# Four graph layers in one kernel: the second layer's message products in three bfloat16 parts, with the weights split on GpSimd

**Profiler page.** One profiled execution on the slowest core, in us unless ns is written; L12 is line 12 of the kernel. 1 busy time (PEld: TensorE's weight loads), 2 busy tenths in 40 slices (PEclk: granted clock), 3 DMA queues, 4 the chain that ended last, 5 costly groups with the idle time before them and its releaser, 6 DMA issues.

```text
span 973.0 us, 9230 instructions
## 1 busy us (share of the span) xinstructions
PE 724.8 (74%) x3247; PEld 364.3 (37%) x3247; DVE 561.8 (58%) x905; ACT 392.6 (40%) x620; POOL 115.4 (12%) x135
## 2 busy tenths in 40 slices
PE   4649948994971137999996163784799999899894
PEld 4534423331441122444444033331344444354352
DVE  3891057996124566888886877797455445420403
ACT  5870040000011117777773472704466566500404
POOL 0000000001777200000001003435000000000000
PEclk9898968997985558999998575798799999989998
DMA  7769500001111000000000013951000000295001
GB/s 267 304 250 417 206 0 0 1 0 49 51 50 49 19 8 1 1 1 0 1 1 0 1 45 122 417 210 30 1 1 1 1 0 1 114 423 197 1 1 44
DMA packets 22751, 79.86 MB, mean 82 GB/s; under 512 B 2992, under 2 KB 12208, under 8 KB 14512
## 3 DMA queue, kind: packets, MB, share of 16 engines
q1 hardware_dynamic: 17840, 57.22, 15.2%
q0 software_dynamic: 4864, 22.03, 6.3%
HBM read 58.26 MB, written 20.97 MB: 81 GB/s over the span
## 4 chain that ended last, share of the span: by engine, by line
PE 53%; DVE 21%; POOL 7%; ACT 6%; issue 5%; DMA 1%; DVEq 0%; SPq 0%; ACTq 0%; POOLq 0%
PE PS L460 13%; PE PS L794 8%; DVE arena L1153 7%; POOL arena L392 7%; PE PS L810 6%; PE PS L666 5%; ACT arena L851 5%; PE PS L640 4%; PE PS L539 3%; PE PS L655 2%; DVE arena L1230 2%; DVE arena L1229 2%; DVE arena L1159 2%; PE PS L499 2%; PE PS L488 1%
## 5 line engine op out<-in xcount | busy, mean ns | idle before, releaser
L460 PE MATMUL PS<-AT,arena 128*128 128x512 bf16 x768 | 172.3, 388 | 27.7 <-DVE arena L1153 27.7
L851 ACT ACTIVATE arena<-PS 128x1024 f32<-128x1024 f32 (+4 forms) x73 | 65.5, 917 | 308.4 <-PE PS L460 107.8
L851 ACT ACTIVATE arena<-arena 128x1024 f32<-128x1024 f32 (+17 forms) x130 | 124.9, 961 | 123.3 <-DVE arena L1156 90.6
L460 PEld LDWEIGHTS PS<-AT,arena 128*128 128x128 bf16 x768 | 76.5, 100 | 122.4 <-issue 31.4
L392 POOL DMA_INDIRECT arena<-scaled_features,arena x64 | 64.7, 1011 | 254.8 <-DMA scaled_features<-arena 235.6
L794 PE MATMUL PS<-AT,arena 128*128 x372 | 87.1, 384 | 0.0
L851 ACT ACTIVATE arena<-arena,S 128x128 f32<-128x128 f32 (+1 forms) x106 | 72.6, 686 | 21.9 <-DVE S L1156 17.7
L1159 DVE SCALAR_TENSOR_TENSOR arena<-arena 128x1024 f32<-128x1024 f32 (+3 forms) x48 | 58.7, 1223 | 28.8 <-ACT arena L851 28.5
L1153 DVE TENSOR_TENSOR arena<-PS,arena 128x1024 f32<-128x1024 f32 (+8 forms) x46 | 58.0, 1267 | 28.8 <-ACT arena L851 14.1
L1153 DVE TENSOR_TENSOR arena<-arena 128x512 f32<-128x512 f32 (+7 forms) x28 | 32.8, 1182 | 64.8 <-DMA arena<-scaled_features,arena 62.6
L539 PE MATMUL PS<-arena 128*128 128x512 f32 x128 | 60.6, 617 | 11.3 <-DVE arena L1153 9.4
(11 more groups left out here) (203 smaller groups left out, 958.7 us busy)
## 6 DMA issues: line engine op xcount, KB each, us to landing
arena<-in_adj_dram SPq DMA_DIRECT2D x16, 1024.0 KB, 8.3
adjacency_transposed<-AT SPq DMA_DIRECT2D x16, 1024.0 KB, 15.7
AT<-adjacency_transposed SPq DMA_DIRECT2D x16, 1024.0 KB, 20.2
scaled_features<-arena SPq DMA_DIRECT2D x1, 1024.0 KB, 5.1
arena<-scaled_features,arena POOLq DMA_INDIRECT x64, 2.5
features<-XC SPq DMA_DIRECT2D x1, 1024.0 KB, 6.3
weighted_features<-arena SPq DMA_DIRECT2D x1, 1024.0 KB, 37.3
out_dram<-XC SPq DMA_DIRECT2D x4, 256.0 KB, 2.3
```

The lines of the kernel that those rows point to most:

```text
L460: ins = nc.tensor.matmul(ACC[:, bank(n)], lhs[:, k, :], src[:, k, bank(n)], start=first and lhs is XSh and src is ATh, stop=last and lhs i ...
L851: return nc.scalar.activation(out_, in_, func, **kw)
```

**Starting point.**

- median of 3 runs: 975.17 us
- profiled execution: 974.76 us, span 973.0 us
- PE busy: 724.8 us, 74% of the span, 3247 instructions
- DVE busy: 561.8 us, 58%
- ACT busy: 392.6 us, 40%
- POOL busy: 115.4 us, 12%, 135 instructions
- share of the chain that ended last, L666 (messages): 6%
- the same, L640 (distances): 4%

**Task.**

```python
x_tan = _logmap0(x, c)
x_loc = _logmap(x[:, None, :], x[None, :, :], c)       # 2048 x 2048 x 128
left, right = x_tan @ att_w[:d], x_tan @ att_w[d:]
att = jax.nn.sigmoid(left[:, None] + right[None, :] + att_b) * adj
support_t = jnp.einsum('ij,ijd->id', att, x_loc)
out = _proj(_expmap(x, support_t, c), c)
```

**Modification.** The features and the weights are each split into a bfloat16 high part and a bfloat16 remainder, and the message product becomes three bfloat16 products. VectorE splits the features once, ahead of the loop. GpSimd splits the weights of each unit: a copy to bfloat16, then a subtraction. The messages of a unit are issued one unit later than before. `fM` has two buffers instead of three, which makes room for two buffers of each part, and ScalarE writes a buffer again once GpSimd has made its low part.

```diff
-        fM = [at(40, U), at(44, U), at(56, U)]
+        fM = [at(40, U), at(44, U)]
+        XMDh, XMDl = tiles(at(8, N, BF16)), tiles(at(12, N, BF16))
+        fMh, fMl = [at(56, U, BF16), at(58, U, BF16)], [at(60, U, BF16), at(62, U, BF16)]
...
+            with pool.Else():
+                pool.wait_ge(*reached("message_features"))
+                for u in range(H * T):
+                    pool.wait_ge(s_fm, u + 1)
+                    if u >= 2:
+                        pool.wait_ge(s_fmm, u - 1)
+                    nc.gpsimd.tensor_copy(fMh[u % 2], fM[u % 2]).then_inc(s_mh, 1)
+                    pool.wait_ge(s_mh, u + 1)
+                    nc.gpsimd.tensor_tensor(fMl[u % 2], fM[u % 2], fMh[u % 2], ALU.subtract).then_inc(s_ml, 1)
...
                 def far_messages(u):
                     ih, j = divmod(u, T)
-                    pe.wait_ge(s_fm, u + 1)
+                    pe.wait_ge(s_ml, u + 1)
                     if u == T:
                         pe.wait_ge(*reached("far_sums0"))
-                    for n in range(UB):
-                        c = slice(n * BANK, (n + 1) * BANK)
-                        ins = nc.tensor.matmul(ACC[:, c], XMD[:, j, :], fM[u % 3][:, c], start=j == 0, stop=j == T - 1)
+                    for lhs, part in ((XMDh, fMh), (XMDl, fMh), (XMDh, fMl)):
+                        for n in range(UB):
+                            c = slice(n * BANK, (n + 1) * BANK)
+                            ins = nc.tensor.matmul(ACC[:, c], lhs[:, j, :], part[u % 2][:, c],
+                                                   start=j == 0 and lhs is XMDh and part is fMh,
+                                                   stop=j == T - 1 and part is fMl)
                     ins.then_inc(s_fmm, 1)
...
-                    if u >= 1:
-                        far_messages(u - 1)
+                    if u >= 2:
+                        far_messages(u - 2)
                     if u + 1 < H * T:
                         adjacency_unit(u + 1)
+                far_messages(H * T - 2)
                 far_messages(H * T - 1)
...
-                    if u >= 3:
-                        act.wait_ge(s_fmm, u - 2)
-                    f(fM[u % 3], WRK[:, (u % 2) * U:(u % 2) * U + U], ACT.Square, scale=-2.0,
+                    if u >= 2:
+                        act.wait_ge(s_ml, u - 1)
+                    f(fM[u % 2], WRK[:, (u % 2) * U:(u % 2) * U + U], ACT.Square, scale=-2.0,
...
-                tt(XMD, XM, bc("cd"), ALU.add).then_inc(raises("message_features"), 1)
+                far_link(tt(XM, XM, bc("cd"), ALU.add))
+                nc.vector.tensor_copy(XMDh, XM).then_inc(raises("message_features_high"), 1)
+                dve.wait_ge(*reached("message_features_high"))
+                tt(XMDl, XM, XMDh, ALU.subtract).then_inc(raises("message_features"), 1)
...
-                    m, v = fM[u % 3], fV[u % 3]
+                    m, v = fM[u % 2], fV[u % 3]
```

More of the change, by code:

```diff
@@ L67 @@
     "far_vector": ["scaled", "far_diagonal", "left_diagonal", "far_biases", "scaled_T_low", "alpha_low",
-        "source_row_low", "message_features", "far_tangent"],
+        "source_row_low", "message_features_high", "message_features", "far_tangent"],
 }
@@ L176, in gnn_stack_program @@
         TN = tiles(at(48, N))
-        XMD = tiles(at(8, N))
         ELR = at(16, N)
@@ L262, in gnn_stack_program @@
         s_fm, s_fmm = sem("far_message_weight_ready"), sem("far_messages_asummed")
+        s_mh, s_ml = sem("far_message_weight_high_ready"), sem("far_message_weight_low_ready")
         s_path = sem("pool_knows_path")
```

**Outcome.** The kernel now needs 3.2% more time.

The changed kernel takes 1005.27 us (median of 4 runs, 1000.91 to 1010.24) against 974.83 us (973.73 to 975.18) for the kernel before on the same chip: ratio 1.0316, 95% interval 1.0261 to 1.037. It is slower by 30.4 us, and its runs scatter over 9.3 us where those of before scatter over 1.5 us. The profiled execution took 1010.24 us, with a span of 1008.5 us: it was the slowest of the four, 35.5 us longer than the profiled execution of the kernel before (974.76 us), so sums of terms read from the two traces are to be held against 35.5 and not against 30.4. In the kernel before, the message products (L666) had 5.3% of the chain that ended last, not 6%.

What follows compares the result with a forecast made beforehand. The prediction took GpSimd's split, closed over two weight buffers and excluding VectorE's first product, to bound the loop: +17 us there and +9 outside the rounds, total +26, so 1000 us, range 978 to 1025.

Steps and rivals of the forecast that it cites:

- the hold-up: VectorE's first product per unit, reading two SBUF tensors, and GpSimd's split exclude one another: about 4.85 us a unit, +17 us.
- the likely side: Whole kernel: slower after the change, chance 0.86, at 1000 us.
- the turn: Between the two halves of the loop: one unit later, +2 us.
- TensorE's saving: Message products: six bfloat16 products replace four float32 passes, worth 0.43 x 32 = 14 us if nothing else binds.
- TensorE's unit: Message loop: TensorE's time per unit falls from 4.31 to 3.87 us.
- The copy: GpSimd's cast of a unit's weights to bfloat16, 1024 elements: estimated 1.05 us.
- the subtraction: GpSimd's low part of a unit's weights, reading two tensors: estimated 1.05 to 2.1 us.
- The round without hold-up: Split, square, VectorE's operations and handovers over two weight buffers: 8.5 us per two units, 4.2 each, a gain of 0.1.
- the price of a unit: Message loop with the exclusion: about 4.85 us a unit against 4.31, 0.54 x 32 = +17 us.
- The two further VectorE passes over the features: Ahead of the loop: two more VectorE passes over 2048 elements of features, up to +4 us.
- The end of the loop: After the last unit: the last split delays the last messages, 3.15 - 0.43 = +3 us.
- the other side: Subtraction costs 1.05 us, nothing is blocked, TensorE's 3.87 us holds: -14 + 7 gives 968 us; faster had chance 0.10.

**Why the prediction was right, and where it was off.**

**The main cause.** The kernel is 30.4 us slower because the split of the message weights on GpSimd stands in a closed round over two buffers (copy, subtraction, square of the unit after next, three VectorE operations), and because GpSimd's operations and VectorE's first product, which reads two tensors from SBUF, hold each other up inside that round. With both taken away, a third weight buffer and that product reading PSUM, the kernel took 972.55 us against 973.81 before and ran at TensorE's 3.89 us a unit. (With the product reading PSUM the sigmoid is left out of the weights; this shows the cause and gives no usable kernel.) Taking away only the hold-up gave 983.43 us, only the two-buffer limit 981.82 us. The two gains, about 22 and 23 us, do not add up: with the hold-up gone the round still takes 8.36 us for two units; with a third buffer GpSimd is busy nearly all the time, 4.20 us a unit, 1.0 of it waiting.

**Right: the likely side and its reason.** The prediction said 1000 us, range 978 to 1025, slower at 0.86; 1005.27 was measured. Its sum was short: it forecast +26 us, and the same terms, read from the two traces, make +35.0 (3.6 ahead of the loop, 23.1 in the ordinary units, 2.5 at the turn between the two halves of the loop, 5.8 at the end). That fits the 35.5 us between the two profiled executions; the 30.4 us between the medians is less because the changed kernel's profiled execution was the slowest of its four. The idea that TensorE's saving would be covered by the split of the weights was right. With only 16 columns split in nearly all units the kernel took 975.02 us, so neither the bfloat16 products nor the later messages explain the loss.

**Right: the sizes of the single steps.** TensorE's unit was forecast at 3.87 us and came to 3.89 once nothing else bound. The copy was put at 1.05 us and took 1.04 undisturbed; the subtraction at up to 2.1 and took 2.13. The round without hold-up was put at 4.2 us a unit; 4.18 was measured with the product reading PSUM.

**Right, but only supposed: the hold-up.** It was inferred from one cast of 16 columns that took 1.02 us, with VectorE as a guess. The operation that ran beside that cast in the kernel before is another kind than the one the prediction applied it to:

```profile
568.68 1.26 DVE L1156 TENSOR_SCALAR arena<-arena,S 128x1920 bf16<-128x1920 f32 x1
```

It reads one large tensor from SBUF, and the cast (568.99 us, 1.02 long) ends within 0.1 us of it. That fits VectorE as the cause, but it shows nothing of operations with two SBUF tensors, so this step of the inference was lucky. The size of the hold-up on such a cast was read rightly: in the kernel that splits 16 columns, a copy of 128x16 with no VectorE product beside it took 0.20 us. The trace of the changed kernel shows the hold-up in both directions: the product grows from 1.22 to 1.52 or 3.03 us, the subtraction from 2.13 to 2.99, the copy from 1.04 to 1.96, while the two VectorE operations with one operand in PSUM keep 1.22 and 1.28 us. With the product reading PSUM no operation of the three is stretched. The Trainium skill, "SBUF — State Buffer", section "Who interferes with whom", says that a VectorE instruction with two SBUF inputs contends with a GpSimd instruction that reads SBUF, and that issue order decides which one blocks; the trace agrees: with the subtraction first it takes its 2.13 us and the product 3.03; with the product first the subtraction takes 2.99.

**Off: the price of a unit.** The prediction expected that the hold-up gives one steady pattern of 4.85 us a unit against 4.31, +17 us over 32 units. There are two, 4.75 and 5.53 us, depending on which operation comes first, and the mean over the ordinary units (all but the one at the turn) is 4.97. The old mean was also not 4.31 but 4.20, since the first units after the start and after the turn ran at 3.7 to 3.8. The term is +23.1 us, 6 more than forecast, the largest miss of the sum; the longer of the two patterns had not been foreseen.

**Partly off: the ends.** The two further VectorE passes over the features were put at up to +4 and cost 3.6 us (1.23 and 2.29); the turn was put at +2 and cost 2.5. The end of the loop, where the last messages wait for the last split, was put at +3 and cost 5.8. The last split explains 2.8, by the kernel with the third buffer and the product reading PSUM. The other 3.0 is TensorE's clock, which the prediction left out: TensorE had been busy for 1.69 of the 6 us up to the end of that wait, and from 549 us of the span, 2 us ahead of its end, the granted clock was 0.50, the lower level of 1.2 GHz. The last six message products took 2.75 us at it, against 1.48 at a granted clock of 1.00 in the kernel with the third buffer and the product reading PSUM, and the 32 products behind them 5.55 (granted clock 0.68, at both levels) against 3.85.

**Off: the other side.** The best case, TensorE alone setting the pace, was put at 968 us; with the hold-up and the two-buffer limit gone it is 972.55, and that with the sigmoid left out. There the ordinary units win 30 x (4.20 - 3.86) = 10 us, the turn gives back 3.1, the passes ahead of the loop 3.6 and the end 2.8. The turn costs more because the last messages of the first half are issued one unit later on TensorE: they end 7.9 us after VectorE starts on unit 16, where they ended 4.8 us after it before, and ScalarE squares unit 17 only when it has emptied their sums.

**What to carry to other kernels.**

When work is moved to an idle engine, count it into the round that each buffer makes, from its writer through all readers back to the writer; a spare engine costs time there as soon as the round divided by the number of buffers exceeds the pace of the busiest engine (here 8.36 / 2 = 4.18 us against 3.89, even without the hold-up). GpSimd beside VectorE is not free parallel work: here a product of 1.22 us took up to 3.03 beside it. Look for VectorE operations with two SBUF inputs near it, and see whether one of them can come from PSUM; the cast that took 1.02 us beside an operation with one large SBUF input says that these need not be the only ones. And add up the start, the turns and the end before a small gain per unit is multiplied by the units: with the hold-up and the two-buffer limit gone, 10 us in the units were worth 1 us in all. The best kernel here that does all the work, with the third buffer alone, took 981.82 us and is still slower than the one before.

**What was not expected of the hardware.**

Two steady patterns of the same loop, 4.75 and 5.53 us a unit, exist in one execution. The longer one ran for 3 units near the start and for 8 behind the turn, and each time the loop then passed to the shorter and stayed there until the turn or the end; what makes it pass is not shown. A different share of the two would fit the wider scatter of the changed kernel's runs (1000.91 to 1010.24 us; the kernel before has 971.29 to 976.22 over its 19 later runs): at 0.78 us a unit, an estimate from the two patterns, 9.3 us are 12 units in the other pattern. Only one execution was traced, so that link is not shown.

A blocked operation does not look idle: its waiting is inside its recorded duration. A copy of 16 columns beside a VectorE product shows 1.03 us of busy time, and 0.20 us without one; the subtraction's 2.99 us hold 0.86 us of waiting.
